# Eight-core transformer stack: where TensorE's filler products stand in the state layers' reads, at the end of a cross-attention and ahead of a mixture

### What does this kernel compute?

```python
def rat_read(res, W, gamma, beta, num_outputs):        # a state layer's read
    x = res.reshape(b, l, H, C)                         # H = 128, C = 4
    y = jnp.einsum('blhc,hoc->bloh', x, W)
    mu, var = y.mean(-1, keepdims=True), y.var(-1, keepdims=True)
    yn = (y - mu) * jax.lax.rsqrt(var + EPS)
    return yn * gamma + beta                            # then q, k, v = yn_o @ qkv_w[o].T
...
x = x + _L0_xattn_ref(_layernorm(x), ...)               # state layer: read, attention, write, read, context, write
x = x + _L0_ffn_ref(_layernorm(x), ...)
x = x + _L1_xattn_ref(_layernorm(x), ctx, ctx, 0, mask) # cross-attention, 32 heads, 8 key heads
x = x + _L1_ffn_ref(_layernorm(x), ...)                 # mixture: base product + top-2 of 8 low-rank experts
x = x + _L2_xattn_ref(_layernorm(x), ...)               # state layer
x = x + _L2_ffn_ref(_layernorm(x), ...)                 # mixture
x = x + _L3_xattn_ref(_layernorm(x), ctx, ctx, 0, mask)
x = x + _L3_ffn_ref(_layernorm(x), ...)
```

### Which lines change?

It alters only the numbers of filler products, in three places.

- `read_in` of both state layers (k is 0 or 1): two more after the low weights' turn of layer 0, one more in each layer ahead of the first tile's turn and one more ahead of the second's. In layer 1 the two ahead of `projected` go.
- cross-attention: two ahead of the value products of the last tile and two ahead of the last outputs' transpose, where there were none.
- mixture 0: five for two ahead of the wait for `x_ok`, four for three ahead of `mv_ok`, three for one ahead of the first transposes. Mixture 1 (k = 1) keeps its numbers.

```diff
@@ read_in(k)
                 if k == 0:
                     low_turned(k)
-                    keep_warm(3, 2)
+                    keep_warm(3, 4)
                 delta_weights(k)
-                keep_warm(3, 4 if k else 2)
+                keep_warm(3, 5 if k else 3)
                 turn_read(k, 0, 3, 0)
-                keep_warm(3, 2)
+                keep_warm(3, 3)
                 turn_read(k, 0, 3, 1)
                 if k:
-                    keep_warm_until(3, (2, wmc_ok(k, 1)))
+                    keep_warm_until(3, (0, wmc_ok(k, 1)))
                 projected(k, 0)
                 projected(k, 1)
@@ cross()
+                    if j == NJ + 1:
+                        keep_warm(4, 2)
                     if j >= 2:
                         values(j - 2)
...
+                keep_warm(4, 2)
                 outputs(NU // 2 - 1)
@@ mixture(k)
-                keep_warm_until(2, (2, x_ok([2, 4][k], 1)), (3, mv_ok(j, 1)))
+                keep_warm_until(2, (2 if k else 5, x_ok([2, 4][k], 1)), (3 if k else 4, mv_ok(j, 1)))
                 for u in units:
-                    keep_warm(2, 1)
+                    keep_warm(2, 1 if u or k else 3)
                     turn_tile(TILES[k][u], xn_ok(j, u + 1))
```

### Where does the old version spend its time?

How to read it: one execution, slowest core, us unless ns; L and a number is a source line. 1 busy time by engine, 2 the same in 40 slices (tenths; PEclk the granted TensorE clock), 3 DMA queues, 4 the chain that set the end, 5 groups by cost and what they waited for, 6 DMA issues and landing times.

```text
span 356.9 us, 5936 instructions; the slowest of 8 cores (352.0 to 356.9 us)
## 1 busy us (share of the span) xinstructions
PE 326.3 (91%) x2196; PEld 213.1 (60%) x2196; DVE 212.1 (59%) x578; ACT 184.1 (52%) x320; POOL 90.6 (25%) x176
## 2 busy tenths in 40 slices
PE   6899999997999998999999979999998778999975
PEld 4686568775999964444444355676555545556344
DVE  7756557477476668867677343877342646755131
ACT  2384578575554554599999820265423106751010
POOL 7702224855234414001010043310120500011000
PEclk9988799999999999999999989999999999999999
DMA  7999997050000009991000000230000002720000
GB/s 180 301 268 322 300 279 153 2 208 2 1 2 0 2 2 233 340 343 58 2 2 1 2 0 1 75 135 3 0 0 2 0 0 77 237 101 0 2 0 15
DMA packets 12532, 32.56 MB, mean 91 GB/s; under 512 B 1348, under 2 KB 5076, under 8 KB 12248
## 3 DMA queue, kind: packets, MB, share of 16 engines
q1 hardware_dynamic: 12196, 32.17, 30.2%
q10 hardware_dynamic: 308, 0.02, 0.1%
HBM read 32.06 MB, written 0.13 MB: 90 GB/s over the span
## 4 chain that ended last, share of the span: by engine, by line
PE 67%; DVE 17%; ACT 7%; issue 5%; POOL 4%; DVEq 0%; POOLq 0%; ACTq 0%
PE ps L555 8%; PE ps L971 5%; PE ps L1066 4%; PE ps L1297 3%; PE ps L1108 3%; PE ps L868 3%; PE ps L1251 3%; PE ps L996 3%; PE ps L1197 3%; PE ps L1045 2%; PE ps L1079 2%; DVE stats L1789 2%; PE ps L1318 2%; POOL rstd L2361 2%; PE ps L1182 2%
## 5 line engine op out<-in xcount | busy, mean ns | idle before, releaser
L555 PE MATMUL ps<-zero 128*128 128x512 f32 x299 | 89.7, 420 | 9.9 <-POOL sel L2590 2.7
L555 PEld LDWEIGHTS ps<-zero 128*128 128x128 f32 x299 | 53.4, 196 | 27.0 <-issue 3.3
L2139 DVE CUSTOM_DVE_ANT_0 junk<-ps,mask_q 128x512 bf16<-128x512 f32 x64 | 41.2, 688 | 13.1 <-PE ps L1066 13.1
L1681 ACT ACTIVATE px<-ps 128x1024 f32<-128x1024 f32 x32 | 32.7, 1021 | 4.4 <-PE ps L1091 3.3
L1066 PE MATMUL ps<-kx,qt 64*128 64x512 f32 x64 | 24.5, 463 | 1.2 <-ACT qt L1378 0.2
L1091 PE MATMUL ps<-qm,kx 64*128 64x512 f32 x64 | 24.4, 468 | 0.1
L1108 PE MATMUL ps<-px,vx 128*32 128x256 f32 x256 | 20.0, 385 | 0.5 <-ACT px L1681 0.5
L2360 POOL TENSOR_SCALAR ve<-mv 128x1 f32<-128x1 f32 (+1 forms) x16 | 5.5, 343 | 53.1 <-DVE mv L1790 43.6
L1066 PEld LDWEIGHTS ps<-kx,qt 64*128 64x128 f32 x64 | 10.0, 184 | 13.4 <-DVE qst L2139 6.5
L2408 POOL TENSOR_TENSOR u<-sp 128x384 f32<-128x384 f32 x6 | 5.3, 888 | 47.0 <-DVE sp L2006 47.0
L1378 ACT ACTIVATE ps<-maskk 128x1024 f32<-128x1024 f32 x14 | 14.4, 1029 | 3.7 <-DVE qst L2139 3.3
(11 more groups left out here) (358 smaller groups left out, 766.0 us busy)
## 6 DMA issues: line engine op xcount, KB each, us to landing
wg<-in_wg SPq DMA_DIRECT2D x2, 1792.0 KB, 16.3
wu<-in_wu SPq DMA_DIRECT2D x2, 1792.0 KB, 25.4
wdn<-in_wd SPq DMA_DIRECT2D x2, 1792.0 KB, 10.3
mw<-in_mw SPq DMA_DIRECT2D x2, 1552.0 KB, 8.0
dq<-in_dq SPq DMA_DIRECT2D x1, 2816.0 KB, 25.7
gq<-in_gq SPq DMA_DIRECT2D x1, 2752.0 KB, 19.2
uq<-in_uq SPq DMA_DIRECT2D x1, 2752.0 KB, 16.5
rw<-in_rw SPq DMA_DIRECT2D x2, 758.0 KB
```

Source lines behind the costliest of these rows:

```text
L555: pe.matmul(ps[:, bank, :], v("zero")[:, 0:1].broadcast_to([P, P]), v("zero")[:, 0:1].broadcast_to([P, 4 * P]), start=True, stop=True)
L1681: act.activation(v("px%d" % (j % 4))[:, :, :], ps[:, bank:bank + 2, :], ACT.Exp).then_inc(px_ok.sem, 1)
L2139: dve.tensor_tensor_reduce(v("junk")[:, i % 2, :], ps[:, bank, :], mask, 1.0, -3.0e38, ALU.add, ALU.max, place).then_inc(xm_ok.sem, 1)
```

### How long did it take before?

| | |
|---|---|
| time, median of 3 runs | 358.43 us (358.24 to 358.58) |
| the profiled execution's own time | 358.62 us |
| its span, slowest core (core 4) | 356.9 us |
| spans of cores 0 to 7 | 352.0, 355.4, 354.0, 353.4, 356.9, 356.6, 353.6, 352.7 us |
| mean granted clock of cores 0 to 7 | 1.000, 0.986, 0.989, 0.995, 0.981, 0.981, 0.995, 0.995 |
| busy on core 4 | TensorE 326.3 (91%), VectorE 212.1 (59%), ScalarE 184.1 (52%), GpSimd 90.6 (25%) |
| filler products on core 4 | 299, 89.7 us busy |

### What did the forecast say?

The end was taken as set by VectorE, GpSimd and TensorE chains with idle gaps that halve TensorE's clock. Both drops gone plus 0.4 us gives 355.1, one staying about 356.5; forecast 355.9 us between them, range 354.4 to 358.5.

### Faster or slower?

The edit saved 0.57% of the run time.

The changed kernel is faster: ratio of the changed to the kernel before 0.9943, 95% interval 0.9927 to 0.996, from the undisturbed ones of 21 executions of each. That is 2.0 us of 358.6, a time of about 356.6 us, inside the forecast range of 354.4 to 358.5. The median over all 21 executions was 357.36 us against 358.6.

A forecast was written before the change was run, and what follows sets the result against it.

The forecast's parts named there:

- the second case: One of the first and late clock drops stays on some core: 355.4 less 0.4 sets the end, time about 356.5 us.
- the 2.9 us that the forecast gave the two drops together: Drops after the first read and at 211 to 213 us: together cost core 4 about 2.9 us, against core 2's 354.0.
- the strongest rival: Second read: the two products taken off the chain carry the whole gain, ratio 0.994 to 0.996; no chance given.
- The middle drop, in the first attention, stays and sets the end: First attention, 34 to 38 us: nothing added ahead; a core with this drop alone ends at 354.0 - 0.4 = 353.6 us.
- That the added products fit into the idle time: Around the residual's event: three more products need about 0.65 us, the gap is 0.90; no delay at full clock.
- The slow side of the forecast: Drops stay or move; at halved clock each added product costs 0.43 us on the path: about 360 us, slower 0.10.
- The second read's 0.4 us: Second read: two products taken away lie on the chain with 0.44 us, a gain on all cores of up to 0.4.
- From the slowest core's span to the time: Whole kernel: slowest core 353.6 us, 3.3 less than before, gives a time of about 355.1 us.
- the likeliest case of the forecast: Both targeted drops go: slowest core has the middle drop alone, 353.6 us, time about 355.1 us.

### Why was the prediction right, and where its sizes were off?

The forecast was 355.9 us, faster, between a case in which the clock drops after the first read and after the cross-attention are both gone (355.1) and one in which one of the two stays on some core (356.5). The measured time is about 356.6 us. That it falls on the number of the second case is chance: in the trace both drops are gone, and the 1.5 us above 355.1 come from two terms that were sized too favourably, the last two below.

**The main cause, shown.** The gain is TensorE clock that no longer falls to half (1.2 GHz of 2.4) on the slowest core in two places. Before, three of eight cores fell after the first read and four around 210 us, right after the cross-attention; two cores did both and also fell in the first attention, and these set the end with 356.9 and 356.6 us, against 352.0 on the one core that never fell. In the changed kernel's trace no core falls in those two places, and the latest core reaches mixture 0's first base product at 213.63 us instead of 216.36, 2.7 us earlier. The other executions bear this out: beside the experiments, 57 of 162 undisturbed cores (mean clock above 0.97) of the kernel before took 356.4 us or more at a mean clock of 0.981 or less, as the two cores with all three drops did, and in the 21 executions of the changed kernel none of 144 did. A core that fell in neither kernel gained only 0.2 us over the whole span (352.0 to 351.8), so the products do nothing by themselves.

**Each group works on its own drop.** With only the ten late products added, around the end of the cross-attention and ahead of the mixture, no core of 16 fell around 210 us, and the latest start of the mixture was 214.7 us, 1.6 earlier than before; cores with the other two drops took 355.2 and 355.3 us, about 1.6 less than with all three. With only the four products of the first read added none of 16 fell after the first read, while 5 of them still fell around 210 us; a core with the middle and the late drop took 355.7 us, 1.2 less than with all three. So the 2.9 us that the forecast gave the two drops together holds. With only the second read changed (two products off, one more ahead of each of its turns) the drops were as frequent as before (7, 4 and 4 of eight cores), and cores with equal drops had equal spans within 0.2 us. So the strongest rival, that the two products taken off the second read's chain carry the gain, is refuted. What it is in a product that keeps the clock is not settled: with every added product cut to 8 columns the first drop was back, on 4 of eight cores, but not the late one. The Trainium skill (TensorE: Matmul & The Clock Gate, section "What's actually happening") says that the clock is gated by how busy the engine has been of late, and that the window it is judged by runs free of the kernel. By that rule some cores fall at a weak spot and others do not, and the trace agrees: one program, one execution, four cores of eight falling around 210 us.

**The middle drop, in the first attention, stays and sets the end: right.** Nothing was added right ahead of it, and in the changed kernel's trace one core still has it and takes 354.0 us where its neighbours take 351.8. Over all nine traces it stood on 27 of 72 cores, with no clear tie to any of the edits.

**That the added products fit into the idle time: right.** Ahead of the event that tells of the residual 0.90 us of idle time shrank to 0.24, and the transposes behind the layer norm waited for VectorE as before (0.25 us instead of 0.68). The slow side of the forecast, fillers at half clock on the path, did not come about because the clock no longer falls there.

**The second read's 0.4 us: mis-sized.** The forecast took the two products removed ahead of the second read's projection, 0.44 us, as gain on every core. On core 0, which has the full clock in both kernels, the time from the start of the second turn to the start of the projection went from 0.83 us (229.91 to 230.74) only to 0.62 (229.84 to 230.46), since something else comes last then. Most likely it is ScalarE, though the trace names no releaser for that wait: its copies of the first turned tile, three at 0.40 us each (six in 2.42), start at 229.16 in the changed kernel, end near 230.4, and the projection starts at 230.46. The heads' turn behind the projections starts 0.20 us earlier (234.12 against 234.32), 0.07 of which was there before the read. That leaves 0.13 us.

**From the slowest core's span to the time: mis-sized.** The forecast took the 1.5 us between the slowest span and the median time before (356.9 and 358.43) as fixed, and 353.6 us as the slowest span. On average over the twelve undisturbed executions of the changed kernel the slowest core took 354.4 us, 0.8 more, and the time was 356.5, 2.1 above the span. In the executions of the changed kernel whose slowest core took 353.8 to 354.1 us, the likeliest case of the forecast, the time was 355.7 to 356.6 us, 1.7 to 2.5 above the span. The slowest core also varied, from 352.9 to 355.6 us in the twelve undisturbed executions, with times of 354.85 to 358.35. In three of them a core had 355.5 or 355.6 us at a clock of 0.986, as the core with the middle and the late drop had before (355.4 at 0.986). No trace was taken of those, so whether the late drop still occurs at times, or another one stands beside the middle one, stays open. The same holds for 11 of the 96 cores of these executions, which took 352.9 to 353.2 us at 0.995, as no core of the trace did. The kernel before took 358.2 to 358.7 us in 12 of its 15 undisturbed executions, and in the one with a trace two cores with all three drops set the end; the changed one ends where the drops of that execution put it, at 354.85 to 358.35 us.

### What carries over to other kernels?

When a program runs on several cores and some cores show a lower mean clock at equal work, make a table of the granted clock by stretch and core before looking at the chain of waits: the chain of the slowest core shows long matrix products, not the gap that made them long. Price each drop by a core that has only that one, and fill the idle time just ahead of the first low stretch with filler products, as many as the idle time holds; here fourteen of them in idle gaps took 2.7 us off the slowest core at that point and cost a core at full clock nothing. Such prices do not simply add up: here the cores with only one drop lost 0.7, 2.0 and 1.6 us, and one with all three lost 4.9. Expect the end to pass to the next drop, and the time to spread out over executions.

### What did the runs show of the hardware that was not expected?

- Around 210 us, filler products of 8 columns kept the clock as well as those of 512. With ten of them none of 16 cores of two kernels fell, against 13 of 32 in four traces without late products (the kernel before, the second read's changes alone, and the first read's alone twice). Ahead of the first read's end the same cut, four products with 8 columns, left 4 of eight cores falling, where four with 512 left none of 32. What the small ones have in common with the large ones is the instruction and its weight load; which of these counts, and why it is enough in one place only, was not taken apart.
- The Trainium skill (TensorE: Matmul & The Clock Gate, section "Wait — 56ns, not 53.3ns?") gives 2.5 ns on top of the columns for products one behind the other at full clock, which for 512 columns is 0.216 us by an estimate from that page. The traces are close to it: four fillers in a row took 0.88 us on the changed kernel's core 5, 0.22 each.
- With only the late products added, so without a late drop and with the second read as before, 4 of 16 cores fell for the first time in the second read, 227 to 235 us, at a price of about 1 us (353.0 against 352.0 us). A drop that is filled away may thus come up in the next weak spot. In the one trace of the changed kernel no core of eight did so, but with the second read's changes alone three of eight, at 0.81 by then, fell to half there. So its one more product ahead of each turn does not always prevent it.
